# The last stage of a four-layer residual kernel: one stretch of transposes, projections on two pairs of banks, output bias on GpSimd

## The diff under test

The 16 groups of transposes come one after the other over four PSUM banks (0, 1, 6, 7), with even groups evicted by VectorE and odd ones by ScalarE into one buffer for each chunk; these buffers lie where the Toeplitz matrices were. The four projections follow, alternating between banks 6 and 7 and banks 0 and 1. Then come all output rows, both halves of the batch together for each chunk and tile. ScalarE takes tanh, absolute value and exponential of two chunks before the logarithms of both. VectorE prepares the decay before it copies `u`. The output bias is added by GpSimd after the matmuls of `u`. Blocks of removed lines that stand in the kernel above are left out here.

```diff
         x3r = carve(P, B)
         cp_rows, cp_cols = carve(D), carve(KT, P)
         decay_data = carve(CN)
-        cvT = carve(KT, CN), carve(KT, CN)
+        cvT = [[toeplitz.rearrange("p d t -> p (d t)")[:, c:c + KT * CN].rearrange("p (k n) -> p k n", k=KT)
+                for c in (2 * j * KT * CN, (2 * j + 1) * KT * CN)] for j in range(4)]
         bt, ct, soft, st3, y3 = (carve(2, CN) for _ in range(5))
         out_rows_sb = carve(16, 2, D)
         assert taken[0] <= overlay
...
         u_done = sem("u_done")
         conv_ps = sem("conv_ps")
         cvt_ps = sem("cvt_ps")
-        cvt_done = sem("cvt_done")
+        cvt_done = [sem(f"cvt_done_{e}") for e in range(2)]
         bc_ps = sem("bc_ps")
         b_done = sem("b_done")
         ct_done = sem("ct_done")
...
         def since(t, begin):
             return not isinstance(t, int) or t >= begin
+
+        out_order = [4 * j + 2 * h + i for j in range(4) for i in range(2) for h in range(2)]
+
+        def turn_bank(n):
+            return (0, 1, 6, 7)[n % 4]
+
+        def bc_banks(j):
+            return (6, 7) if j % 2 == 0 else (0, 1)
         def sp_tail(sp):
             def load(landed, dst, src):
...
                     sp.dma_start(x3r[row:row + 1], x3s[t % 2][:, k, :]).then_inc(st_x3r[t % 2], 16)
             out_tiles = out.rearrange("b t n -> (b t) n").rearrange("(m q p) n -> m p q n", q=2, p=P)
-            for m in range(16):
+            for m in out_order:
                 j, h, i = m // 4, m // 2 % 2, m % 2
                 sp.wait_ge(o_done[m % 2], m // 2 + 1)
                 sp.dma_start(out_tiles[8 * h + 2 * j + i], out_rows_sb[:, m]).then_inc(st_out, 16)
...
                 x.then_inc(conv_ps, 1)
+            def turn_conv(n):
+                j, h, i = n // 4, n // 2 % 2, n % 2
+                pe.wait_ge(cvt_done[n % 2], count(2 * (n // 2 - 1)))
+                for b in range(4):
+                    q = h * 32 + j * CB + i * 4 + b
+                    x = pe.transpose(psum[:, turn_bank(n), b * P:(b + 1) * P], conv[:, :, q], ident)
+                x.then_inc(cvt_ps, 1)
+
+            def project_conv(j):
+                for e in range(2):
+                    pe.wait_ge(cvt_done[e], 16)
+                pe.wait_ge(b_done, count(j - 1))
+                pe.wait_ge(ct_done, count(j - 1))
+                for w, bank in enumerate(bc_banks(j)):
+                    for k in range(KT):
+                        for h in range(2):
+                            x = mm(psum[64 * h:64 * h + 64, bank, :], wp[:, k, w * NS:(w + 1) * NS],
+                                   cvT[j][h][:, k, :], start=k == 0, stop=k == 1)
+                x.then_inc(bc_ps, 1)
+
+            def out_rows(j, i):
+                banks = 2 + i, 4 + i
+                pe.wait_ge(o_done[i], 2 * j)
+                for h, bank in enumerate(banks):
+                    for q in range(2):
+                        b0 = h * 32 + j * CB + 4 * i + 2 * q
+                        for k in range(KT):
+                            mm(psum[:, bank, q * D + k * P:q * D + (k + 1) * P],
+                               xT_all[:, k, b0:b0 + 2, :].rearrange("p b t -> p (b t)"), ident,
+                               start=q + k == 0, stop=False, is_transpose=True, skip_group_check=True)
+                pe.wait_ge(yy_done, j + 1)
+                for q in range(2):
+                    t = 2 * i + q
+                    for h, bank in enumerate(banks):
+                        x = mm(psum[:, bank, q * D:(q + 1) * D],
+                               y3[64 * h:64 * h + 64, j % 2, t * P:(t + 1) * P], wo3[64 * h:64 * h + 64, :],
+                               start=False, stop=q == 1, skip_group_check=True)
+                        if q == 1:
+                            x.then_inc(yo_ps, 1)
+
             pe.wait_ge(u_done, 4)
             pe.wait_ge(conv_done[0], 8)
             pe.wait_ge(conv_done[1], 8)
+            for n in range(16):
+                turn_conv(n)
+            for j in range(4):
+                project_conv(j)
             pe.wait_ge(bo_done, KT)
...
             for j in range(4):
...
+                for i in range(2):
+                    out_rows(j, i)
         def dve_tail(dve):
             tt = dve.tensor_tensor
...
             dve.wait_ge(ld3, LD3)
...
             dve.wait_ge(col3, 1)
             dve.scalar_tensor_tensor(out=cols3[:, 9:11], in0=cols3[:, 3:5], scalar=0.0, in1=cols3[:, 7:9],
                                      op0=ALU.max, op1=ALU.add).then_inc(col3, 1)
...
             dve.wait_ge(col3, 3)
             dve.tensor_scalar(cols3[:, 12:13], cols3[:, 11:12], -1.0, 1.0, ALU.mult, ALU.add
                               ).then_inc(col3, 1)
-            dve.wait_ge(u_ps, 4)
             dd = decay_data.rearrange("p (b t) -> p b t", t=T)
             dve.memset(dd, 1.0).then_inc(col3, 1)
             dve.wait_ge(col3, 5)
...
             dve.wait_ge(col3, 6)
             dve.tensor_scalar(dd, dd, cols3[:, 12:13], None, ALU.mult).then_inc(col3, 1)
+            for j in range(4):
+                dve.wait_ge(u_ps, j + 1)
+                dve.tensor_scalar(u[:, j, :], psum[:, j % 2, :], cols3[:, 0:1], None, ALU.add
+                                  ).then_inc(u_done, 1)
+
             for i in range(8):
                 dve.wait_ge(conv_ps, i + 1)
                 dve.tensor_copy(conv[:, 8 * i:8 * i + 8, :],
...
                 dve.wait_ge(yo_ps, count(4 * (j - 1)))
                 tt(y3[:, j % 2, :], st3[:, j % 2, :], ct[:, j % 2, :], ALU.mult).then_inc(yy_done, 1)
...
+            def out_copy(j):
+                dve.wait_ge(yo_ps, 4 * j + 2)
+                for m in (4 * j, 4 * j + 2):
+                    dve.tensor_copy(out_rows_sb[:, m].rearrange("p q n -> p (q n)"), psum[:, 2 + m % 4, :]
+                                    ).then_inc(o_done[0], 1)
+
+            def copy_conv(n):
+                j, h, i = n // 4, n // 2 % 2, n % 2
+                conv_t = psum[:, turn_bank(n), :].rearrange("p (b k t) -> p b k t", k=KT, t=T)
                 dve.wait_ge(cvt_ps, n + 1)
...
+                for k in range(KT):
+                    dve.tensor_scalar(
+                        cvT[j][h][:, k, i * 256:(i + 1) * 256].rearrange("p (b t) -> p b t", t=T),
+                        conv_t[:, :, k, :], cols3[:, 5 + k:6 + k], None, ALU.add).then_inc(cvt_done[0], 1)
+
+            def steps_in(j):
                 dve.wait_ge(bc_ps, j + 1)
                 dve.wait_ge(v_done, count(j - 1))
-                dve.tensor_scalar(bt[:, j % 2, :], psum[:, 6, :], cols3[:, 1:2], None, ALU.add
+                dve.tensor_scalar(bt[:, j % 2, :], psum[:, bc_banks(j)[0], :], cols3[:, 1:2], None, ALU.add
                                   ).then_inc(b_done, 1)
...
+
+            def states(j):
+                dve.wait_ge(b_done, j + 1)
+                softplus(j)
+                drive(j)
+                scan(j)
+                read_out(j)
+
+            for n in range(0, 16, 2):
+                copy_conv(n)
+            steps_in(0)
+            steps_in(1)
+            states(0)
+            steps_in(2)
+            states(1)
+            steps_in(3)
+            out_copy(0)
+            states(2)
+            out_copy(1)
+            states(3)
+            out_copy(2)
+            out_copy(3)
         def act_tail(act):
             ac = act.activation
...
             wave(act, step)
-            def log_part(dst, src, n0):
+            def exp_part(dst, src, n0):
                 ac(dst, src, ACT.Abs).then_inc(abs_done, 1)
                 act.wait_ge(abs_done, n0 + 1)
                 ac(dst, dst, ACT.Exp, scale=-1.0).then_inc(ex_done, 1)
+
+            def log_part(dst, n0):
                 act.wait_ge(ex_done, n0 + 1)
                 return ac(dst, dst, ACT.Ln, bias=1.0)
             act.wait_ge(ld3, LD3)
-            log_part(cols3[:, 7:9], cols3[:, 3:5], 0).then_inc(col3, 1)
+            exp_part(cols3[:, 7:9], cols3[:, 3:5], 0)
+            log_part(cols3[:, 7:9], 0).then_inc(col3, 1)
             act.wait_ge(u_ps, 4)
             for i in range(8):
-                if i == 1:
-                    for k in range(KT):
-                        x = xT_all[:, k].rearrange("p b t -> p (b t)")
-                        ac(x, x, ACT.Identity, bias=cols3[:, 13 + k:14 + k]).then_inc(bo_done, 1)
                 act.wait_ge(conv_ps, i + 1)
                 ac(conv[:, 64 + 8 * i:64 + 8 * i + 8, :],
                    psum[:, 3 + 2 * (i % 2), :].rearrange("p (d b) -> p d b", b=B), ACT.Copy
                    ).then_inc(conv_done[1], 1)
...
+            def copy_conv(n):
+                j, h, i = n // 4, n // 2 % 2, n % 2
+                conv_t = psum[:, turn_bank(n), :].rearrange("p (b k t) -> p b k t", k=KT, t=T)
+                act.wait_ge(cvt_ps, n + 1)
+                for k in range(KT):
+                    ac(cvT[j][h][:, k, i * 256:(i + 1) * 256].rearrange("p (b t) -> p b t", t=T),
```

(48 more changed lines are left out.)

## The program it belongs to

```python
x = x + _L0_cond_ref(x, cond_1024, ...)     # attention, gate, feed-forward
x = x + _L1_cond_ref(x, cond_1024, ...)     # tanh recurrence over 64 steps
x = x + _L2_cond_ref(x, cond_1024, ...)     # LSTM over 64 steps
x = x + _L3_cond_ref(x, cond_1024[:, None, :], ...)

def _L3_cond_ref(x, conv_w, conv_b, Wp, bp, Ws, bs, A_log, dt_log, Wo, bo):
    x_pad = jnp.pad(x, ((0, 0), (K - 1, 0), (0, 0)))
    conv = conv_b + sum((x_pad[:, k:k + L, :] * conv_w[k, 0] for k in range(K)))
    proj = conv @ Wp + bp
    B_t = jax.nn.softplus(proj[..., :N])           # N = 64
    C_t = jnp.tanh(proj[..., N:])
    u = x @ Ws + bs
    decay = 1.0 - jax.nn.softplus(dt_log) * jax.nn.softplus(A_log)
    # scan over the steps:
    #   state = decay * state + softplus(dt_log) * B_t * u
    #   y     = C_t * state
    return y @ Wo + bo
```

## The kernel as it stood

| what | us |
|---|---|
| median of 3 runs (lowest, highest) | 1056.7 (1055.08, 1057.56) |
| the profiled execution's own time | 1059.34 |
| its span in the trace | 1057.6 |
| last step of the recurrences ends | about 962.3 |
| matmuls of `u` | 963.5 to 973.5 |
| convolution, first matmul to last eviction | 973.5 to 992.3 |
| first transpose of the convolution | 992.4 |
| end of TensorE's last matmul | 1054.4 |

### Profiler output for the unedited kernel

One profiled execution on the slowest core, in us unless ns is written; L12 is line 12 of the kernel. 1 busy time (PEld: TensorE's weight loads), 2 busy tenths in 40 slices (PEclk: granted clock), 3 DMA queues, 4 the chain that ended last, 5 costly groups with the idle time before them and its releaser, 6 DMA issues. The chain is left out here.

```text
span 1057.6 us, 26292 instructions
## 1 busy us (share of the span) xinstructions
PE 975.9 (92%) x9518; PEld 737.4 (70%) x9518; DVE 578.7 (55%) x1473; ACT 496.9 (47%) x1293; POOL 193.7 (18%) x359
## 2 busy tenths in 40 slices
PE   6779998999999999999999897899999999998688
PEld 4557877877877778778778784677777777774445
DVE  2565865765765757657666722344444444444364
ACT  1135564654655554645646532344444444443344
POOL 1022221221131221222222211111111111110000
PEclk9999999999999999999999998999999999998889
DMA  8431211303213211212220046400000000000013
GB/s 253 139 114 21 73 49 41 101 20 82 58 36 83 60 40 60 60 40 68 51 54 28 10 141 115 68 15 12 15 12 15 14 14 14 13 15 10 2 40 120
DMA packets 72496, 57.49 MB, mean 54 GB/s; under 512 B 41216, under 2 KB 57088, under 8 KB 72448
## 3 DMA queue, kind: packets, MB, share of 16 engines
q1 hardware_dynamic: 72448, 56.84, 20.9%
HBM read 35.71 MB, written 12.71 MB: 46 GB/s over the span
## 5 line engine op out<-in xcount | busy, mean ns | idle before, releaser
L474 PE MATMUL psum<-arena 128*64 128x384 f32 x1024 | 201.4, 488 | 3.5 <-DVE arena L653 2.9
L1243 PE MATMUL psum<-arena 128*128 128x128 f32 x1024 | 122.5, 277 | 2.5 <-ACT arena L1568 1.9
L1252 PE MATMUL psum<-arena 128*128 128x256 f32 x512 | 123.5, 396 | 0.6 <-ACT arena L1598 0.6
L1243 PEld LDWEIGHTS psum<-arena 128*128 128x128 f32 x1024 | 116.7, 192 | 5.6 <-issue 3.4
L480 PEld LDWEIGHTS psum<-arena 128*64 128x64 f32 x1024 | 72.2, 135 | 67.1 <-issue 67.1
L1390 DVE TENSOR_REDUCE arena<-psum 128x16 f32<-128x1024 f32 x32 | 39.2, 1224 | 134.9 <-PE psum L1155 134.9
L1252 PEld LDWEIGHTS psum<-arena 128*128 128x128 f32 x512 | 98.0, 197 | 14.9 <-ACT arena L1598 0.8
L793 ACT ACTIVATE arena<-psum 128x256 f32<-128x256 f32 x64 | 24.6, 384 | 146.4 <-PE psum L474 146.4
L480 PE MATMUL psum<-arena 128*64 128x128 f32 x1024 | 90.3, 272 | 0.0
L474 PEld LDWEIGHTS psum<-arena 128*64 128x64 f32 x1024 | 68.6, 135 | 26.4 <-issue 25.4
L1598 ACT ACTIVATE arena<-psum,arena 128x128 f32<-128x128 f32 x256 | 71.8, 372 | 26.7 <-PE psum L1243 26.6
(11 more groups left out here) (169 smaller groups left out, 1935.0 us busy)
## 6 DMA issues: line engine op xcount, KB each, us to landing
arena<-in_xT SPq DMA_DIRECT2D x16, 512.0 KB, 4.4
vw_dram<-arena SPq DMA_DIRECT2D x32, 256.0 KB, 4.0
arena<-vw_dram SPq DMA_DIRECT2D x64, 128.0 KB, 2.7
arena<-arena SPq DMA_DIRECT2D x64, 64.0 KB, 2.4
arena<-in_x_nat SPq DMA_DIRECT2D x8, 512.0 KB, 3.9
arena<-taps_dram SPq DMA_DIRECT2D x2, 2048.0 KB, 19.1
arena<-arena SPq DMA_DIRECT2D x128, 32.0 KB, 2.9
out<-arena SPq DMA_DIRECT2D x16, 256.0 KB, 2.2
```

Source lines behind the costliest of these rows:

```text
L474: x = mm(psum[64 * h:64 * h + 64, 2 + r, 0:3 * P], src[:, k, :], w[:, k, 0:3, h * P:(h + 1) * P], start=False, stop=w is wh2 and k == 1, s ...
L1243: x = mm(psum[:, 6 + half, j * P:(j + 1) * P], w1[:, k, f * P:(f + 1) * P], x1T[:, k, :], start=k == 0, stop=k == 1)
L1252: x = mm(psum[:, 6, 0:D], hT[:, k, :], w2[:, k, :], start=k == 0, stop=k == FT - 1)
```

## Forecast, written ahead of the run

TensorE was taken to bound the kernel from 962 us: convolution to 983.5, transposes to 995.4, projections to 1009.8, output rows to 1036.4, end to 1040.2, plus 0.8: span 1041. Predicted 1040.5 us, range 1035 to 1049.

## Timing with the edit

Faster: a run takes 1.7% less time than it did.

The change makes the kernel faster: 1039.84 us median (1038.12 to 1040.48, 4 runs) against 1057.13 us for the kernel before in the same runs (1055.08 to 1060.74), a ratio of 0.983 with a 95% interval from 0.981 to 0.985. The profiled execution took 1040.06 us, its span is 1038.3 us.

A forecast was written before the change was run, and what follows sets the result against it.

The forecast's parts named there:

- Eight groups of 1.16 us and one eviction end the convolution near 983.5.: Convolution: without the bias on ScalarE, eight full-clock groups and an eviction of about 0.7 us end it near 983.5, not 992.3.
- Each of the 16 output tiles takes 0.59 us of transposes and 1.07 of products, 26.6 together.: Output rows: 16 tiles at 0.59 us of transposes and 1.07 of products each, 26.6 us together, ending at 1036.4.
- 0.8 us more, for ScalarE's first output copies, which stand behind its last logarithm.: Output rows: 0.8 us added to 1040.2 because ScalarE's first output copies come after its last logarithm; span 1041.
- 11.9 us for the transposes with their last eviction, 14.4 for the four projections.: Between convolution and output rows: 16 turned blocks end near 995.4, then four back-to-back projections of 3.6 us end at 1009.8.
- The two softplus waits of about 7 us leave the path.: Projections and output rows: softplus chains run under projections 2 and 3 and output rows, removing two waits of about 7 us.
- GpSimd's two adds take 11.7 us each and are done near 997.: GpSimd's bias adds of 128x4096: start near 973.5, 11.7 us each, done some 13 us before output rows need them.
- The rival, that they take 55 us together beside VectorE's work: GpSimd's adds take about 55 us instead of 23; output rows begin at 1029, kernel about 1060 us; slower given 0.04.
- The end grows from one eviction to two.: After the last product: two evictions, 1.2 us, plus 2.6 for the last store as before, reaching 1040.2.

## Looking back

### Why the time came out as predicted, and which steps did not

The prediction was 1040.5 us with a range of 1035 to 1049; the measured 1039.84 lies inside, close to its middle. The total came out so close partly by luck, because two wrong terms cancel.

**Main cause.** The kernel went from 1057.1 to 1039.8 us because TensorE, which bounds the last stage, lost three kinds of delay: the wait for the output bias in the convolution (5.3 to 7.8 us), the old order of the stage with its waits (6.6 us), and the separate products of the two halves of the batch in the output rows (2.6 to 4.0 us). Each was put back, or kept alone, in a run:

- With the output bias put back on ScalarE, in the middle of the convolution, the kernel took 1045.1 us, 5.3 more; in two other pairs of kernels that differed by the bias alone, 1047.5 against 1040.7 and 1050.3 against 1042.5, 6.8 and 7.8 more. In the traces the convolution then takes 19.2 instead of 13.9 to 14.2 us; what the totals show beyond these 5 us lies outside the convolution, and no run says where.
- With the new order of the stage alone (bias on ScalarE, output rows of each half by themselves) the kernel took 1050.3 us against 1056.9, so the order is worth 6.6 us. One wait that it removes was tested by itself: in the kernel before, with nothing changed but ScalarE's tanh taken ahead of its softplus chain, the time fell from 1058.2 to 1052.0 us, as the second projection no longer waited 4.1 us and ran at 3.65 instead of 5.72 us. What else the order holds (evictions shared by VectorE and ScalarE, two pairs of banks, the transposes in one stretch) was not tested apart.
- With the output rows of the two halves taken apart the kernel took 1042.5 us, 2.6 more; with the bias on ScalarE as well, 1050.3 against 1046.3, the mean of two runs, so 4.0 more. The intervals of the ratios overlap in both comparisons, so by the totals this part is the least certain, but the traces show it: two tiles' products take 1.06 us side by side, and one tile's products 1.06 us by themselves.

Order and bias are about equal, and which is larger the runs do not settle.

**Step by step.**

- *Eight groups of 1.16 us and one eviction end the convolution near 983.5.* This step failed. It ended, with its evictions, at 986.7, 14.1 us before the first transpose instead of 10.0. The matmuls themselves needed what was forecast (8.8 us busy), but TensorE stopped for 0.97, 1.69 and 1.72 us, in the middle of groups, where no semaphore stands. The stops lie 127 matmul records with as many weight loads apart, and each stretch between them shows one transfer of 16 KB on the queue that carries instructions, while the stops themselves show none. With the bias on ScalarE TensorE waits 5.5 us for it and is busy for 10.2 instead of 8.8 us, at a clock that falls behind the wait, but its stops shrink from 4.4 to 2.7 us: 5.5 + 1.4 - 1.7 makes the 5.2 us that the bias costs there, though it takes ScalarE 7.2. That the stops are loads of instructions is read from this coincidence; no run took them away. The Trainium skill, "Advanced Engine Details and Errata", section "ISA Cache", states cache lines of 16 KB, which it counts as 256 instructions; the trace agrees, with 127 pairs, that is 254 instructions, between stops.
- *Each of the 16 output tiles takes 0.59 us of transposes and 1.07 of products, 26.6 together.* This term was mis-sized, in the other direction. Products that use the lower and the upper 64 partitions run side by side, so that a pair of tiles, one of each half of the batch, needs 2.08 us and eight pairs 16.7. The output rows took 23.0: TensorE waited 2.53 and 0.78 us for output copies, and behind the first wait its granted clock fell to 0.50, the level of 1.2 GHz, where a pair took 1.97 + 2.01 us instead of 1.02 + 1.06. The Trainium skill, "TensorEngine Tiling (Array Packing)", section "Key Properties", lets different tiles of the array load weights and multiply in parallel; the trace agrees, with 1.06 us for the products of one output tile and of two.
- *0.8 us more, for ScalarE's first output copies, which stand behind its last logarithm.* TensorE waited 0.78 us for ScalarE's copies, as forecast, but the longer wait, 2.53 us for VectorE's copies, was not in the sum.
- *11.9 us for the transposes with their last eviction, 14.4 for the four projections.* Both held: 10.5 and 13.9, at a granted clock of 1.00 throughout. This is where the forecast waits of the projections did leave the path.
- *The two softplus waits of about 7 us leave the path.* This was too large, though it did not enter the sum: of the first, TensorE itself had stood still for 4.1 us, and the second had mostly been covered by output rows of earlier chunks, with 0.5 us left.
- *GpSimd's two adds take 11.7 us each and are done near 997.* They took 7.0 each and were done at 987.1: the forecast multiplied the 731 ns of an add of 256 columns by 16, and that was too much. The rival, that they take 55 us together beside VectorE's work, did not come near.
- *The end grows from one eviction to two.* It held: 4.0 us after the last product, against 3.8 forecast.

The two errors, 4.1 us too little for the convolution and 3.6 too much for the output rows, cancel to half a microsecond. The span came out 2.7 us under the forecast 1041, mostly by the transposes (1.4 us less than forecast) and by the matmuls of `u` (8.8 instead of 10.0 us), which the change leaves alone, so that part is chance.

**What stays open.** Executions of one kernel differ by 2 to 8 us here, and one source shows in the traces: the matmuls of `u`, which no edit touched, took from 8.5 us (granted clock 0.83 from 960 to 970 us) to 10.1 us (0.66), according to when the clock came back after the recurrences. The shares of the three parts are therefore known to about 2 us each, not better.

### What to carry to other kernels

When a wait on an engine is removed, look for what it covered: here stops of TensorE's own stood behind it, probably loads of instructions, and taking away 7.2 us of ScalarE's work brought 5.2. Put matmuls of 64 rows on opposite halves of the array beside each other, with nothing of full height between them: the products of two output tiles then took 1.06 us, as long as those of one. Their order within the pair did not matter here. When ScalarE's results release TensorE, let it produce the one that TensorE needs first: moving one tanh was worth 6 us, of which the traces show 3.2 in the wait and 2.1 in the projection behind it, which had run at the lower clock.

### What the hardware showed that was not expected

- Straight-line code of short matmuls stopped at fixed places, after 178, 305 and 432 of the convolution's 512 records, as if it outran its instruction supply. Two windows of the changed kernel: bounds and length in us, busy us of TensorE, its weight loads, VectorE, ScalarE and GpSimd, then granted clock, DMA share and GB/s; the first is a pause, the second the work after it:

```profile
975.70:976.70 1.00, 0.08 (x4) 0.00 (x0) 0.00 (x0) 0.00 (x0) 1.00 (x1) 1.00 0.00 0
976.75:978.95 2.20, 2.20 (x127) 2.07 (x127) 1.39 (x2) 1.20 (x2) 2.20 (x1) 1.00 0.04 7
```

  TensorE, VectorE and ScalarE all stand still in the first; 127 matmul records then run in 2.2 us. With the bias on ScalarE, and GpSimd idle, stops stand at the same three places (0.69, 0.52 and 1.44 us).
- Products of one half of the partitions pass earlier ones of the other half. With the products issued half by half, two records began within 0.03 us and a pair of tiles took 1.14 us, as with alternating halves. The records do not name their half; that the two are of different halves follows from the kernel before, where the four records of a single tile took 1.06 us by themselves, and a window of 0.1 us (1053.30 to 1053.40) holds one of them:

```profile
1053.24 0.48 PE L596 MATMUL psum<-arena 64*128 64x256 f32 x1
```

  The Trainium skill, "TensorE: Matmul & The Clock Gate", section "The mechanism", calls matmuls strictly first in, first out; these rows do not fit that, and the measurement decides.
- What short waits cost in clock differs from run to run: from 1010 to 1020 and from 1020 to 1030 us the granted clock was 0.97 and 0.69 in the changed kernel, with waits of 3.3 us in the output rows, 0.89 and 0.94 in the run with products half by half, with 3.8 us, and 1.00 in both in the run with the bias on ScalarE, with 5.4 us. Windows of the changed kernel, columns as above:

```profile
1018.00:1021.60 3.60, 2.80 (x17) 1.82 (x17) 1.42 (x2) 3.50 (x6) 0.00 (x0) 0.70 0.46 150
1021.60:1025.50 3.90, 3.90 (x17) 2.75 (x17) 3.80 (x7) 0.00 (x0) 0.00 (x0) 0.50 0.50 167
```
